# The state of a selective scan is summed by an identity product on TensorE and copied by ScalarE, not added on VectorE

## The chip, the cores and the metric

The kernel runs on one core of a Trainium2 chip. The time is that of the device for one execution, in microseconds, the median of three runs. Times of the profile count from the start of the profiled span.

## The reference

Eight images of 128 channels, 64 by 64, go through a layer with four scans (rows, columns and both in serpentine order) and a depthwise convolution, and then through an attention and an expert layer. What matters here is one scan:

```python
def step(h, inp):
    dA_t, dt_t, x_t, B_t, C_t = inp
    h = dA_t[:, :, None, None] * h + (dt_t[:, :, None] * x_t)[..., None] * B_t[:, None, None, :]
    y = jnp.einsum('bhdn,bn->bhd', h, C_t)
    return (h, y)
```

There are 8 heads of 32 channels and 64 states, in f32, over the 4096 positions of an image, in each of the four branches. Ahead of the scan stand a projection, a causal convolution of four taps with SiLU and a softplus for dt; behind it a skip, a gate, a normalization and an output projection.

## The kernel before

The scan is computed in chunks of 128 positions. A unit is 256 positions of one branch, so two chunks, j = 0 and 1. Units go round the four branches; a group is four units, one for each branch (i = 0 to 3), a loop body is eight units written out (`BU`), and an image has 64 units, so there are 512 units in all and 1024 chunks. Behind the units of an image comes a part without scans (local convolution, normalization, attention, experts), which the change doesn't touch.

Each engine has its own instruction list, written out by hand in a fixed order, and engines wait for each other by counting semaphores. The state of a branch lies in `state[i]`, 128 partitions (two halves of four heads with 64 states each) by 128 columns, in two slots; chunk j reads slot j and writes slot 1 - j.

For a chunk: TensorE forms the decay exponents in `pd` (`decays`, L484 and L488), transposes the convolved inputs into `pt` and multiplies C and B (`turn_and_pair`, L499 and L501). ScalarE copies the B rows to `btok` (`copy_tokens`, L856) and takes the exponential of `pd` into `ebuf` (`decay_exp`, L861). VectorE makes `gm`, the scaled inputs `xd` (L1165) and `mix` (L1177). TensorE multiplies them into the outputs (`outputs`, L568 and L573), and `add_state` (L557) multiplies `btok` with `xd` into columns XS to XS + 128 of the two-bank tile `px`, the part that the chunk adds to the state. Meanwhile GpSimd multiplies the old state by the chunk's whole decay into `hd[j]` (`decay_state`, L372). VectorE then adds `hd[j]` and `px` into the state's other slot (`update_state`, L1183), which frees `px` and lets GpSimd scale the next one.

TensorE's order in unit k: decays and transposes of chunk 1, outputs and add_state of chunk 0, the gate (`gate`, L581), the input projection three units ahead (`project_x`, L460), decays and transposes of the next unit's chunk 0, add_state and outputs of chunk 1, the spread decays (L510), the output projection of the unit before (`project_out`, L531 and L534), and the last third of the input projection. Branch 2 has the projections for dt in addition (L440), branch 3 the cumulated sums (L446 to L453), of which VectorE makes the split sums (`split_sums`, L1081 to L1094) and ScalarE the factors `ec` (L801).

ScalarE's order in unit k: spread exponential (L886), `store_branch` (L876, L879), `copy_bc` (L822 to L827), B rows and exponential of chunk 1, `copy_c` (L837), the tanh of the gate (L913), B rows and exponential of the next unit's chunk 0, `copy_x` (L808 to L815), the square (`square`, L870), for which project_out waits, and the tanh of the convolution (L832).

VectorE's order in unit k: scaled inputs, outputs of the unit before (`take_outputs`, L1141 to L1151), mix, SiLU (L1116), three convolution taps (L1105), scaled inputs and mix of chunk 1, the gate product (L1209), update_state of chunk 0, three taps, update_state of chunk 1, three taps. In branch 2 the steps of a softplus polynomial (L1056) stand between these taps.

Of the kernel before, what the change touches and what calls it, by code (L numbers as in the profile page):

```python
# [18 lines left out]
P = 128  # L19
# [15 lines left out]
HEAD = 4  # L35
# [20 lines left out]
def hybrid_kernel(nc, a):  # L56

    with ExitStack() as ctx:
# [180 lines left out]
        def head_start(eng, guards):  # L239

            for guard in guards:
                eng.sem_inc(guard, HEAD)
# [182 lines left out]
        def _(pe):  # L425
# [38 lines left out]
            with pe.Fori(0, NB) as b:  # L464
# [73 lines left out]
                def body(gg, head):  # L538
# [12 lines left out]
                    def add_state(k, j, m):  # L551
                        pe.wait_ge((xd0_ready, xd1_ready)[j], HEAD + u + k + 1)
                        pe.wait_ge(state_ready, HEAD + m)
                        if j == 0:
                            pe.wait_ge(bc_copied, HEAD + x + k + 3)
                        for half in range(2):
                            ins = mm(px[half * DS:(half + 1) * DS, XS:XS + P], btok[j][:],  # L557
                                     xd[j][:, 1, half * P:(half + 1) * P], start=True, stop=True, skip_group_check=True)
                        ins.then_inc(state_mm, 1)

                    def outputs(k, j, m):
                        pe.wait_ge(mix_ready, HEAD + m + 1)
# [208 lines left out]
        @block.scalar  # L771
        def _(act):
            af = nc.scalar.activation
            head_start(act, (rstd_ready, ln_ready, dt_exp, cum_exp, bc_copied, conv_tanh_ready, ct_ready, btok_ready, ebuf_ready,
                             squared, tz_ready, decay_ready, branch_copied, power_copied, proj_copied, squares_ready, k_ready,
                             q_ready, xst_ready, x_copied, x_tap0, bc_tap0))
            act.wait_ge(weights_in, 16 * len(loads))
# [61 lines left out]
            with act.Fori(0, NB) as b:  # L839
# [42 lines left out]
                def spread_exp(k, n, v_):  # L882
# [2 lines left out]
                    act.wait_ge(y_taken, HEAD + n - 1)  # L885
                    af(decay[k % 2][:].rearrange("c t n -> c (t n)"), pz[:], ACT.Exp).then_inc(decay_ready, 1)  # L886

                def body(gg, head):
                    u, c = act.snap(b * (NG * NBR) + gg * BU), act.snap(b * (NG * NBR * 2) + gg * 2 * BU)
                    x, a_ = act.snap(b * CONVS + gg * BU), act.snap(b * AHEAD + gg * 2 * BU)  # L890
# [5 lines left out]
                    for k in range(BU):  # L896
                        n, m = u + k, c + 2 * k
                        p, i = k // NBR, k % NBR
                        spread_exp(k, n, v_ + k)
                        if k > 1 or not head:  # L900
                            store_branch((k - 2) % NBR, k - 2, n - 2, g2 + (k - 2) // NBR, half_u + (k - 2) // 2)
                        copy_bc(k + 2, (k + 2) % NBR, b, x + k + 2, v_ + k + 2)
                        copy_tokens(1, n, m + 1, a_ + 2 * k + 1)
                        if i == 3:
                            act.wait_ge(hd_ready, HEAD + m - 6)
                            decay_factors(g17 + p + 1, 1 - p)
                        decay_exp(m + 1, a_ + 2 * k + 1)
                        copy_c(k + 1, v_ + k + 1)
                        if i == 2:
                            step_sizes(g17 + p + 1)  # L910
                        act.wait_ge(z_mm, HEAD + n + 1)
                        act.wait_ge(y4_ready, HEAD + n - 1)
                        af(zg[k % 2][:].rearrange("c j d -> c (j d)"), pz[:], ACT.Tanh, scale=0.5).then_inc(tz_ready, 1)  # L913
                        copy_tokens(0, n + 1, m + 2, a_ + 2 * k + 2)
                        decay_exp(m + 2, a_ + 2 * k + 2)
                        copy_x(k + 3, (k + 3) % NBR, xl_ + k + 3, x + k + 3, v_ + k + 3)
                        if k > 0 or not head:
                            square(k - 1, n - 1)
                        conv_tanh(k + 2, x + k + 2, v_ + k + 2)
# [90 lines left out]
        @block.vector  # L1010
        def _(dve):
            v = nc.vector
            head_start(dve, (quarter_ready, dtx_ready, lna_ready, cum_ready, acc_ready, xbc_ready, mix_ready, xd0_ready, xd1_ready, state_ready,
                             gm_ready, y_taken, y4_ready, branch_normed, zg_ready, fused_ready, centered, normed, kv_summed, x2_ready, weighed,
                             out_ready))
            v.memset(xp[:], 0.0)
# [103 lines left out]
            with dve.Fori(0, NB) as b:  # L1120
# [32 lines left out]
                def body(gg, head):  # L1153
# [4 lines left out]
                    def scale_tokens(k, j, m, q):  # L1158
# [3 lines left out]
                        v.tensor_tensor(gm[j][:], pt[:, XT * P:(XT + 1) * P], upto[:], ALU.mult).then_inc(gm_ready, 1)  # L1162
                        dve.wait_ge(wd_ready, HEAD + g17 + p + 1)
                        dve.wait_ge(y_mm, HEAD + m - 1)
                        v.tensor_tensor(  # L1165
                            xd[j][:].rearrange("c q (h d) -> c q h d", h=NH),
                            pt[:, 0:2 * P].rearrange("c (h d) -> c h d", d=HD)
# [4 lines left out]
                    def mix_pairs(j, m, q):  # L1172
# [3 lines left out]
                        dve.wait_ge(y_mm, HEAD + m - 1)  # L1176
                        v.scalar_tensor_tensor(mix[j][:], ebuf[:], 1.0, gm[j][:].unsqueeze(1).broadcast_to([P, NH, P]),  # L1177
                                               ALU.min, ALU.mult).then_inc(mix_ready, 1)

                    def update_state(i, j, m):  # L1180
                        dve.wait_ge(state_mm, HEAD + m + 1)
                        dve.wait_ge(hd_ready, HEAD + m + 1)
                        v.tensor_tensor(state[i][:, 1 - j, :], hd[j], px[:, XS:XS + P], ALU.add).then_inc(state_ready, 1)  # L1183

                    for k in range(BU):
                        n, m = u + k, c + 2 * k
# [19 lines left out]
                        if i == 2:  # L1206
# [2 lines left out]
                        v.scalar_tensor_tensor(zg[k % 2][:].rearrange("c j d -> c (j d)"),  # L1209
                                               zg[k % 2][:].rearrange("c j d -> c (j d)"), 1.0, pz[:],  # L1210
                                               ALU.add, ALU.mult).then_inc(zg_ready, 1)
                        update_state(i, 0, m)
                        for t in range(XT):
                            if i == 2:
                                softplus(g17 + p + 1, 1 - p, 1 + t)
                            convolve(k + 2, (k + 2) % NBR, b, x + k + 2, 2, t)
                        if i == 2:
                            softplus(g17 + p + 1, 1 - p, 4)
                        update_state(i, 1, m + 1)
                        for t in range(XT):  # L1220
                            if i == 2:
                                softplus(g17 + p + 1, 1 - p, 5 + t)
# [303 lines left out]
```

## Time and profile before

| | |
|---|---|
| median of 3 runs | 10828.53 us |
| lowest and highest | 10813.14 and 10832.57 us |
| profiled execution | 10793.02 us |
| its span | 10791.2 us |
| mean granted TensorE clock | 0.867 of full |
| VectorE, TensorE, ScalarE, GpSimd busy | 83%, 80%, 48%, 14% of the span |

A line of the profile gives the engine, the source line, the operation, what it writes and reads, how many there are, and their busy time. PE is TensorE's products, PEld its weight loads, DVE is VectorE, ACT is ScalarE, POOL is GpSimd. An f32 product is issued as two passes, so a count is twice the number of products in the code; the transposes take one. Behind an arrow in brackets stands how long the engine was idle ahead of a row and what ended that; "issue" means that it waited for nothing that the profile shows. Ends of products are modelled, so that starts are the better measure.

### The profile page before, as it was taken

The numbers are of one execution on the slowest core, as the hardware profiler recorded it, in microseconds if no ns is written. First come the engines' busy times: TensorE is split into PE (matmuls) and PEld (weight loads), VectorE is DVE, ScalarE is ACT, GpSimd is POOL, SyncE is SP. The second block draws the span as 40 slices with busy tenths as digits, with TensorE's granted clock in tenths as the row PEclk, the third lists the DMA queues.
The fourth block names the chain that finished last, engine by engine and source line by source line (L and its number), as shares of the span: only waits on it lengthen the run. The fifth ranks groups of instructions, "written<-read, shape, count | busy, mean of one in ns | idle before, by whom it ended". The sixth has DMA issues, their size and how long they took to land.

```text
span 10791.2 us, 219312 instructions
## 1 busy us (share of the span) xinstructions
PE 8659.7 (80%) x65260; PEld 5595.0 (52%) x65260; DVE 8994.7 (83%) x18365; ACT 5144.1 (48%) x12362; POOL 1540.0 (14%) x2514
## 2 busy tenths in 40 slices
PE   6888778887788878888788887788877888778887
PEld 4555355553555535555355553555535555355553
DVE  7888688886888868888688886888868888688886
ACT  4555245552455524555245552455525555255552
POOL 1111111111111111111111111111121111211102
PEclk8888887888888888889888888888888888888888
DMA  0000000000000000000000000000000000000000
GB/s 22 2 2 2 21 5 2 2 2 20 5 2 2 4 19 5 2 2 5 18 5 2 2 5 19 4 2 2 4 20 3 2 2 4 21 3 2 2 4 22
DMA packets 105516, 74.34 MB, mean 7 GB/s; under 512 B 73304, under 2 KB 93536, under 8 KB 103008
## 3 DMA queue, kind: packets, MB, share of 16 engines
q1 hardware_dynamic: 104160, 57.94, 1.9%
q8 instruction: 646, 10.58, 0.4%
q14 instruction: 710, 5.82, 0.2%
HBM read 40.61 MB, written 17.30 MB: 5 GB/s over the span
## 4 chain that ended last, share of the span: by engine, by line
PE 49%; DVE 23%; issue 17%; ACT 9%; DVEq 2%; ACTq 0%; POOL 0%; SPq 0%; DMA 0%; POOLq 0%
PE px L460 7%; PE pz L581 5%; PE px L534 5%; PE pd L484 3%; PE pd L488 3%; PE pt L501 3%; PE px L659 3%; DVE dtp L1056 3%; DVE arena L1105 2%; PE pyy L568 2%; PE px L440 2%; PE pt L499 2%; ACT arena L813 2%; PE px L557 2%; DVE mix L1177 2%
## 5 line engine op out<-in xcount | busy, mean ns | idle before, releaser
L1105 DVE SCALAR_TENSOR_TENSOR arena<-pre,conv_w,arena 128x256 f32<-128x256 f32 x4752 | 2277.2, 520 | 44.2 <-ACT arena L813 35.0
L372 POOL TENSOR_TENSOR arena<-state,ec 128x128 f32<-128x128 f32 x1024 | 557.7, 550 | 7099.9 <-DVE state L1183 7099.9
L1177 DVE SCALAR_TENSOR_TENSOR mix<-ebuf,gm 128x1024 f32<-128x1024 f32 x1024 | 1247.3, 1218 | 18.1 <-ACT ebuf L861 15.7
L460 PE MATMUL px<-ust,w_in 128*128 128x256 f32 x3216 | 1140.8, 475 | 20.4 <-DVE cum L1094 20.4
L861 ACT ACTIVATE ebuf<-pd 128x1024 f32<-128x1024 f32 x1032 | 1051.9, 1019 | 40.0 <-DVE mix L1177 39.9
L488 PEld LDWEIGHTS pd<-cum,sel 96*128 96x128 bf16 x8256 | 749.5, 111 | 512.9 <-issue 266.7
L484 PE MATMUL pd<-minus,cum 128*128 128x512 bf16 x2064 | 928.7, 450 | 101.5 <-issue 101.5
L531 PE MATMUL px<-wide,ones 128*32 128x64 f32 x8192 | 257.0, 250 | 905.3 <-ACT wide L870 905.3
L856 ACT ACTIVATE btok<-pt 128x64 f32<-128x64 f32 x1032 | 230.0, 223 | 1533.5 <-PE pt L501 1533.0
L488 PE MATMUL pd<-cum,sel 96*128 96x128 bf16 x8256 | 922.4, 241 | 0.0
L460 PEld LDWEIGHTS px<-ust,w_in 128*128 128x128 f32 x3216 | 750.6, 238 | 158.8 <-issue 24.8
L568 PE MATMUL pyy<-mix,xd 128*32 128x128 f32 x16384 | 709.8, 295 | 142.9 <-DVE mix L1177 142.9
L534 PE MATMUL px<-wide,w_out 128*128 128x256 f32 x2048 | 791.8, 523 | 0.0
L1209 DVE SCALAR_TENSOR_TENSOR zg<-zg,pz 128x512 f32<-128x512 f32 x512 | 350.5, 685 | 460.7 <-ACT zg L913 460.3
L531 PEld LDWEIGHTS px<-wide,ones 128*32 128x32 f32 x8192 | 174.8, 122 | 1036.0 <-issue 1022.5
L913 ACT ACTIVATE zg<-pz 128x512 f32<-128x512 f32 x512 | 305.6, 597 | 837.6 <-PE pz L581 837.6
L1165 DVE TENSOR_TENSOR xd<-pt,wd 128x512 f32<-128x512 f32 x1024 | 696.3, 680 | 0.0
L581 PE MATMUL pz<-ust,w_in 128*128 128x256 f32 x2048 | 673.7, 458 | 0.0
L557 PE MATMUL px<-xd,btok 128*64 128x128 f32 x4096 | 475.4, 310 | 242.8 <-ACT ec L801 168.6
L499 PE MATMUL pt<-ident,arena 128*128 128x128 f32 x3096 | 582.0, 302 | 35.5 <-DVE arena L1116 33.7
L568 PEld LDWEIGHTS pyy<-mix,xd 128*32 128x32 f32 x16384 | 410.9, 114 | 357.2 <-DVE mix L1177 173.5
L573 PE MATMUL pyy<-arena,state 64*128 64x128 f32 x4096 | 533.8, 339 | 0.0
(247 smaller groups left out, 17327.1 us busy)
## 6 DMA issues: line engine op xcount, KB each, us to landing
arena<-in_x SPq DMA_DIRECT2D x9, 2048.0 KB, 7.7
zg<-in_x SPq DMA_DIRECT2D x64, 256.0 KB, 2.9
out<-br SPq DMA_DIRECT2D x128, 128.0 KB, 1.7
power_dram<-power SPq DMA_DIRECT2D x512, 1.0 KB
mix<-power_dram SPq DMA_DIRECT2D x24, 64.0 KB, 2.2
w_in<-in_w_in SPq DMA_DIRECT2D x1, 1296.0 KB
w_out<-in_w_out SPq DMA_DIRECT2D x4, 128.0 KB
expert_w<-in_expert_w SPq DMA_DIRECT2D x1, 512.0 KB
```

Of the source, the lines that this page charges most:

```text
L460: ins = mm(px[:, t * UT:(t + 1) * UT], w_in[:, i, DIN + t * P:DIN + (t + 1) * P], ust[p][i][:], start=True, stop=True, skip_group_check=True)
L484: mm(pd[:, half * 512:(half + 1) * 512], part, minus[:, r:r + 4, :].unsqueeze(3).broadcast_to([P, 4, 32, 4]), start=True, stop=False, skip ...
L488: ins = mm(pd[:, half * 512 + h * Q:half * 512 + (h + 1) * Q], sel[:, r + h:r + h + 1].broadcast_to([96, P]), part[0:96, :], start=False, ...
L499: nc.tensor.transpose(pt[:, t * P:(t + 1) * P], xbc[k % 2][:, t, j * Q:(j + 1) * Q], ident[:])
L534: ins = mm(px[:, UT:2 * UT], w_out[:, i, t, :], y4[k % 2][:, t, :], start=(t == 0), stop=(t == 1), skip_group_check=True)
L557: ins = mm(px[half * DS:(half + 1) * DS, XS:XS + P], btok[j][:], xd[j][:, 1, half * P:(half + 1) * P], start=True, stop=True, skip_group_c ...
L568: mm(within[(h % 4) * HD:(h % 4 + 1) * HD, h // 4, j * Q:(j + 1) * Q], xd[j][:, 0, h * HD:(h + 1) * HD], mix[j][:, h, :], start=True, stop ...
L581: ins = mm(pz[:, t * UT:(t + 1) * UT], w_in[:, i, t * P:(t + 1) * P], ust[p][i][:], start=True, stop=True, skip_group_check=True)
L861: af(ebuf[:].rearrange("c h t -> c (h t)"), pd[:], ACT.Exp).then_inc(ebuf_ready, 1)
L1105: ins = v.scalar_tensor_tensor(o, pre[k % 2][:, t, r:r + UT], conv_w[:, i, t, r:r + 1], o, ALU.mult, ALU.add)
L1165: v.tensor_tensor(xd[j][:].rearrange("c q (h d) -> c q h d", h=NH), pt[:, 0:2 * P].rearrange("c (h d) -> c h d", d=HD) .unsqueeze(1).broad ...
L1177: v.scalar_tensor_tensor(mix[j][:], ebuf[:], 1.0, gm[j][:].unsqueeze(1).broadcast_to([P, NH, P]), ALU.min, ALU.mult).then_inc(mix_ready, 1)
```

## The change

For each chunk, add_state leaves the sum open and adds a third product to it, the identity matrix with `hd[j]`, so that `px` holds the new state; ahead of it TensorE waits for GpSimd's `hd_ready`. ScalarE copies `px` into the state's other slot (`keep_state`) and raises `state_ready`, for chunk 0 behind the tanh of the gate, for chunk 1 between the exponential and copy_x. VectorE's update_state is gone. In scale_tokens VectorE waits for `state_mm` as well, since nothing else on its list does so any more.

```diff
                         for half in range(2):
-                            ins = mm(px[half * DS:(half + 1) * DS, XS:XS + P], btok[j][:],
-                                     xd[j][:, 1, half * P:(half + 1) * P], start=True, stop=True, skip_group_check=True)
-                        ins.then_inc(state_mm, 1)
+                            mm(px[half * DS:(half + 1) * DS, XS:XS + P], btok[j][:],
+                               xd[j][:, 1, half * P:(half + 1) * P], start=True, stop=False, skip_group_check=True)
+                        pe.wait_ge(hd_ready, HEAD + m + 1)
+                        mm(px[:, XS:XS + P], ident[:], hd[j], start=False, stop=True, skip_group_check=True).then_inc(state_mm, 1)
...
+                def keep_state(i, j, m):
+                    act.wait_ge(state_mm, HEAD + m + 1)
+                    af(state[i][:, 1 - j, :], px[:, XS:XS + P], ACT.Copy).then_inc(state_ready, 1)
...
                         af(zg[k % 2][:].rearrange("c j d -> c (j d)"), pz[:], ACT.Tanh, scale=0.5).then_inc(tz_ready, 1)
+                        keep_state(i, 0, m)
                         copy_tokens(0, n + 1, m + 2, a_ + 2 * k + 2)
                         decay_exp(m + 2, a_ + 2 * k + 2)
+                        keep_state(i, 1, m + 1)
                         copy_x(k + 3, (k + 3) % NBR, xl_ + k + 3, x + k + 3, v_ + k + 3)
...
                         dve.wait_ge(y_mm, HEAD + m - 1)
+                        dve.wait_ge(state_mm, HEAD + m - 1)
                         v.tensor_tensor(
...
-                    def update_state(i, j, m):
-                        dve.wait_ge(state_mm, HEAD + m + 1)
-                        dve.wait_ge(hd_ready, HEAD + m + 1)
-                        v.tensor_tensor(state[i][:, 1 - j, :], hd[j], px[:, XS:XS + P], ALU.add).then_inc(state_ready, 1)
...
-                        update_state(i, 0, m)
...
-                        update_state(i, 1, m + 1)
```

The semaphore `state_ready` moves from VectorE's start list to ScalarE's.

## Rows read from the trace of the kernel before

**Rows 1.** The page: busy time, shares of the chain, GpSimd's scaling of the state.

```profile
PE 8659.7 (80%) x65260; PEld 5595.0 (52%) x65260; DVE 8994.7 (83%) x18365; ACT 5144.1 (48%) x12362; POOL 1540.0 (14%) x2514
...
PE 49%; DVE 23%; issue 17%; ACT 9%; DVEq 2%; ACTq 0%; POOL 0%; SPq 0%; DMA 0%; POOLq 0%
...
L372 POOL TENSOR_TENSOR arena<-state,ec 128x128 f32<-128x128 f32 x1024 | 557.7, 550 | 7099.9 <-DVE state L1183 7099.9
```

**Rows 2.** Windows of the first image's scan: length, busy time by engine, clock, DMA.

```profile
66.00:1099.00 1033.00, 858.79 (x7509) 594.24 (x7510) 908.15 (x1908) 562.14 (x1394) 124.46 (x239) 0.86 0.01 3
```

**Rows 3.** Timeline of VectorE, its gate products of branches 2, 3, 0, 1, 2.

```profile
354.36 0.69 DVE L1209 SCALAR_TENSOR_TENSOR zg<-zg,pz 128x512 f32<-128x512 f32 x1 [3.33 <-ACT zg L913]
...
371.70 0.68 DVE L1209 SCALAR_TENSOR_TENSOR zg<-zg,pz 128x512 f32<-128x512 f32 x1
...
384.03 0.68 DVE L1209 SCALAR_TENSOR_TENSOR zg<-zg,pz 128x512 f32<-128x512 f32 x1
...
397.78 0.69 DVE L1209 SCALAR_TENSOR_TENSOR zg<-zg,pz 128x512 f32<-128x512 f32 x1 [0.49 <-ACT zg L913]
...
415.93 0.69 DVE L1209 SCALAR_TENSOR_TENSOR zg<-zg,pz 128x512 f32<-128x512 f32 x1 [3.25 <-ACT zg L913]
```

**Rows 4.** Chain that ended last, a unit of branch 1: start, length, what.

```profile
454.22 0.49 PE px L531 x16
...
460.41 0.37 PE px L557 x4
...
463.93 0.43 PE pt L501 x2
```

**Rows 5.** Waits of the whole span: total us, times, longest.

```profile
PE px L531 <- ACT wide L870: 905.3, 512, 2.0
...
PE pyy L568 <- DVE mix L1177: 142.9, 189, 3.1
```

**Rows 6.** Timeline of TensorE, rows with a wait.

```profile
259.42 0.64 PE L568 MATMUL pyy<-mix,xd 128*32 128x128 f32 x16 [0.89 <-DVE mix L1177]
...
272.16 0.65 PE L568 MATMUL pyy<-mix,xd 128*32 128x128 f32 x16 [0.54 <-DVE mix L1177]
...
454.22 0.49 PE L531 MATMUL px<-wide,ones 128*32 128x64 f32 x16 [1.96 <-ACT wide L870]
...
491.90 0.65 PE L568 MATMUL pyy<-mix,xd 128*32 128x128 f32 x16 [0.34 <-DVE mix L1177]
...
494.42 0.44 PE L557 MATMUL px<-xd,btok 128*64 128x128 f32 x4 [1.46 <-ACT ec L801]
```

**Rows 7.** Timeline of ScalarE, B rows and exponential in branch 1.

```profile
464.38 0.22 ACT L856 ACTIVATE btok<-pt 128x64 f32<-128x64 f32 x1 [1.90 <-PE pt L501]
464.50 1.02 ACT L861 ACTIVATE ebuf<-pd 128x1024 f32<-128x1024 f32 x1
```

**Rows 8.** Timeline of VectorE, update_state of chunk 0 and what follows, branch 2.

```profile
481.31 0.28 DVE L1183 TENSOR_TENSOR state<-arena,px 128x128 f32<-128x128 f32 x1
481.50 0.22 DVE L1056 SCALAR_TENSOR_TENSOR dtp<-dtp,dte 128x64 f32<-128x64 f32 x1
```

**Rows 9.** Timeline of TensorE's weight loads, chunk 1 of branch 1.

```profile
463.85 0.29 PEld L501 LDWEIGHTS pt<-arena 64*128 64x128 f32 x2 [0.17 <-issue]
464.27 0.20 PEld L557 LDWEIGHTS px<-xd,btok 128*64 128x64 f32 x4
```

**Rows 10.** ScalarE's groups by form, copies out of px: busy us, mean ns, idle.

```profile
L823 ACT ACTIVATE pre<-px 128x256 f32<-128x256 f32 x528 | 197.7, 375 | 0.0
...
L876 ACT ACTIVATE power<-px 128x64 f32<-128x64 f32 x512 | 113.8, 222 | 418.0 <-PE px L534 417.6
```

**Rows 11.** Windows, TensorE alone: length, busy, clock, DMA; the second is part of the first.

```profile
448.74:462.50 13.76, 11.80 (x111) 0.88 0.02 3
454.00:457.00 3.00, 2.78 (x22) 0.58 0.00 0
263.27:276.01 12.74, 10.24 (x111) 1.00 0.02 1
```

More of the change, by code:

```diff
@@ L773, in _ @@
             af = nc.scalar.activation
-            head_start(act, (rstd_ready, ln_ready, dt_exp, cum_exp, bc_copied, conv_tanh_ready, ct_ready, btok_ready, ebuf_ready,
+            head_start(act, (state_ready, rstd_ready, ln_ready, dt_exp, cum_exp, bc_copied, conv_tanh_ready, ct_ready, btok_ready, ebuf_ready,
                              squared, tz_ready, decay_ready, branch_copied, power_copied, proj_copied, squares_ready, k_ready,
@@ L1012, in _ @@
             v = nc.vector
-            head_start(dve, (quarter_ready, dtx_ready, lna_ready, cum_ready, acc_ready, xbc_ready, mix_ready, xd0_ready, xd1_ready, state_ready,
+            head_start(dve, (quarter_ready, dtx_ready, lna_ready, cum_ready, acc_ready, xbc_ready, mix_ready, xd0_ready, xd1_ready,
                              gm_ready, y_taken, y4_ready, branch_normed, zg_ready, fused_ready, centered, normed, kv_summed, x2_ready, weighed,
```

## The prediction

> **What bounds the kernel now.** I read the page first, then the stage windows, then one engine's timeline over several units, then the chain of waits through one unit. The page gives no single bound: VectorE is busy for 83% of the span and TensorE for 80%, and the chain that ended last runs over TensorE for 49%, VectorE for 23% and ScalarE for 9% [rows 1]. In the scan of one image, which holds the whole change, VectorE is busy for 908 of 1033 us and TensorE for 859, at a mean granted clock of 0.86 [rows 2]. The two take turns, so the question is which one ends last in which part of a unit.
>
> A group is four units (branches 0 to 3), and there are 128 groups (8 images of 16). VectorE's gate product, one a unit, marks the time [rows 3]. From branch 2 to 3 it takes 17.34 us (354.36 to 371.70): this is where the softplus and the split sums sit, and VectorE doesn't wait at its end. From 3 to 0 it takes 12.33, from 0 to 1 13.75 with a wait of 0.49 for ScalarE's tanh, from 1 to 2 18.15 with a wait of 3.25. VectorE waits there for something that comes over TensorE.
>
> The chain through the unit of branch 1 names it [rows 4]. ScalarE ends the square (L870), TensorE starts project_out at 454.22, runs without a break through the out projection, the output products, add_state at 460.41, the gate and the next transposes until 464.36, 10.14 us of the unit's 13.76 [rows 4, 11]. In the other 3.6 us ScalarE does the copy of the B rows, the exponential, copy_x and the square, after which TensorE starts the next project_out. So the loop is TensorE and then ScalarE; VectorE is beside it. TensorE stands still before each of the 512 project_outs, 905.3 us in all, 1.8 us each, always for that square [rows 5]. Two things are cheap there: what TensorE does in this pause, and what ScalarE does while it waits for TensorE (1.90 us before the copy of the B rows [rows 7]).
>
> VectorE sets the time in two places: from the gate product of branch 2 to the split sum in branch 3, after which TensorE waits 1.46 us for the exponentials made of it, and where the output products wait for the mixed pairs, 0.89 and 0.54 us in a group in which TensorE ran at the high level of its clock [rows 6].
>
> **The change part by part.** VectorE loses two additions a unit. Each moves its engine by 0.19 us (481.31 to 481.50) [rows 8]. Beside the TensorE and ScalarE loop that buys nothing. It counts from the gate product of branch 2 on: the first saves 0.19; the second stands between two steps of the softplus polynomial, of which the later needs the earlier, so it saves between 0 and 0.19, and I take 0.11. Gain 0.30 us a group, bounds 0.19 and 0.38.
>
> TensorE gains an identity product for each addition, two passes as every f32 product here, with a wait of its own ahead. The nearest row is L501, also a wait and two passes of 128 columns: its weight load stands at 463.85 and the next group's at 464.27, so 0.42 us, of which 0.17 is the engine's own issue [rows 9]. Upper bound outside low clock 0.42; lower bound 0.25, if the wait hides beside the products before it. I take 0.42, since that 0.17 is time in which the engine waited for nothing but its own instructions, which a new wait would bring again. The first of a unit lies on the chain (between 460.41 and the gate). The second follows the last transposes, where ScalarE is already going, and falls into TensorE's 1.8 us pause: nothing, and 0.42 if the pause were gone. What it waits for is early: ScalarE's first state copy follows the tanh by some 0.3 us, GpSimd's scaling takes 0.55 more [rows 1], and that is before the transposes end. GpSimd hears of the state earlier than today, when it waits for VectorE's addition behind the gate product. Nothing else moves, and no DMA is issued.
>
> ScalarE gains two copies of 128 columns out of PSUM. Rows of copies out of PSUM give 222 ns for 64 columns and 375 for 256 [rows 10], so about 0.27; in a row of instructions the next one starts some 0.1 earlier (the 64-column copy takes 0.22, but the exponential starts 0.12 behind it) [rows 7]. Bounds 0.12 and 0.30; I take 0.20. The first copy stands behind the tanh, in ScalarE's 1.90 us wait, and costs nothing there (0.20 without that wait). The second stands between the exponential and copy_x, inside the 3.6 us that TensorE pauses for: behind it are queued copy_x, the square and the conv tanh, and project_out waits for the square. It is on the chain. Its own input, the second add_state, begins at 464.27 and takes 0.37 plus 0.42, to about 465.1 [rows 4, 9]; the exponential before it ends at 465.52 [rows 7], so it does not wait.
>
> The Trainium skill prices the same copy (ScalarE: Activation LUTs, section What ACT_TABLE_LOAD costs): 186 ns plus 0.833 ns a column, with 93 ns of overlap between neighbours, an estimate of 0.20 us for 128 columns. By it the sum below would be the same to 5 us; its 239 and 399 ns for 64 and 256 columns stand some 20 over the rows, and no row here has a plain copy of 128.
>
> The sum for a group. On the chain lie the first identity product of branches 3, 0, 1 and 2: 4 x 0.42 = 1.68. ScalarE's second copy lies on it in branches 3, 0 and 1: 3 x 0.20 = 0.60; in branch 2 it delays project_out, but the next thing that counts is the split sum, and TensorE has the 1.46 us there [rows 6]. VectorE gives back 0.30. Where TensorE waits today for the mixed pairs, the additions first fill that wait. Such waits are 142.9 us in 189 cases; one a group (128) is branch 3's, which lies ahead of the split sum and doesn't count; the other 61 at 0.54 to 0.89 are 33 to 54 us, 0.26 to 0.42 a group, at most 0.77 if branch 3's were only 0.34 [rows 5, 6]. I take 0.40. Net 1.68 + 0.60 - 0.30 - 0.40 = 1.58 us a group, over 128 groups 202 us. The profiled execution took 10793.0 us (span 10791.2), so 10995; the median of the runs is 10828.5, 0.33% above it, and 202 on that is 11030, my forecast, 1.9% slower. The low ends of all terms give 1.00 + 0.36 - 0.38 - 0.77 = 0.21, 27 us; the high ends, with 0.50 for an identity product that falls partly into low clock, give 2.00 + 0.90 - 0.19 - 0.26 = 2.45, 314 us.
>
> **Rivals.** First, the products are cheap: with the wait hidden, 4 x 0.25 in place of 1.68 gives 0.90 a group, 115 us, 10944. Against it speaks the 0.17 us of issue behind the wait [rows 9]. The Trainium skill points the same way (TensorE: Matmul & The Clock Gate, section Back-to-back issue gap): a steady stream of weight loads and 128-column products runs at about 81 ns each, an estimate of 0.16 for two, with which the sum would be 0.54 a group, 69 us. It is a stream without waits, which this is not.
>
> Second, the other side: the clock. In branch 1 of one group TensorE stood still, and from 454 to 457 its clock was 0.58 of full, mostly the lower of its levels, 1.2 against 2.4 GHz; that unit took 13.76 us, while another with 1.00 throughout took 12.74 [rows 11]. The second identity product shortens the pause before project_out, from 1.96 [rows 6] to some 1.74 (it begins 0.42 later and ends 0.20 later). Should that be enough to keep the high level, such a unit takes 12.74 - 0.54 + 0.62 = 12.82, 0.94 less than 13.76, in three stretches a group 361 us at most; some stretches have the high level already, so about 200 less than today: 10630. Against the forecast each such stretch is 13.76 + 0.62 - 12.82 = 1.56 shorter, so it decides once some 130 of the 384 stretches (202 by 1.56) go from low to high. Against it: the pause shrinks by a ninth only, and the stage's 0.86 says that low stretches are the rule. The page on TensorE just named (section Why this matters for your kernels) says to keep the engine continuously busy to hold the high rate; the rows agree in kind.
>
> Third, the clock goes the other way: units now at 12.74 turn into 13.76 ones, as the longer unit shifts the pauses. 0.2 of 384 stretches by 1.0 is another 77 us and more, 11110 to 11200.
>
> Fourth, VectorE is the bound nearly everywhere, and both additions count: 1024 x 0.19 is 195 us less, 10634. For it, 83% busy. Against it, its waits at every gate product of branches 1 and 2 in the low-clock group [rows 3].
>
> **How the numbers follow.** Forecast 0.65, cheap products 0.15, lower clock 0.06, higher clock 0.07, VectorE everywhere 0.03, and 0.04 that hidden places swallow all but 0.2%, which is about what a measurement of this kernel tells from no change. Faster 0.10, same 0.04, slower 0.86. The range takes the forecast's terms to their high ends and the cheap case with some room below: 10890 to 11150.
>
> **What the profile after would show.** Right: weight loads of an identity product from L557's neighbour, 0.42 from the first to the gate's in quiet units; the unit of branch 0 to 1 at 14.3 to 14.4 us in place of 13.75; branch 2 to 3 at about 17.0; the pause before project_out at 1.7; GpSimd waiting for ScalarE. Wrong: a unit that stays under 13.8, a granted clock that leaves 0.85 to 0.88, the second identity product waiting for GpSimd, or ScalarE's second copy waiting for TensorE.

## The result, and the profile after

The changed kernel takes 11077.7 us (median of 4 runs, 11051.1 to 11095.7); the kernel before, run beside it, takes 10820.8 (10788.5 to 10832.6). The ratio is 1.024, 95% interval 1.0207 to 1.0273: 2.4% slower. The profiled execution took 11051.1 us, its span is 258.1 longer than before's.

The page of after, in the lines of [rows 1]:

```profile
PE 9096.0 (82%) x67308; PEld 5934.0 (54%) x67308; DVE 8807.6 (80%) x17341; ACT 5328.6 (48%) x13386; POOL 1501.6 (14%) x2514
...
PE 51%; DVE 21%; issue 14%; ACT 11%; DVEq 2%; ACTq 0%; POOL 0%; SPq 0%; DMA 0%; POOLq 0%
...
L891 ACT ACTIVATE state<-px 128x128 f32<-128x128 f32 x1024 | 284.0, 277 | 0.0
```

TensorE has 436 us more, VectorE 187 less, ScalarE 185 more. The copy never waits (0.0 us idle ahead of 1024). The window of [rows 2] in after, at a clock of 0.85 for 0.86:

```profile
66.00:1099.00 1033.00, 880.77 (x7700) 621.40 (x7700) 863.01 (x1767) 575.96 (x1509) 119.42 (x239) 0.85 0.01 2
```

Waits of after, beside [rows 5]:

```profile
POOL arena L372 <- ACT state L891: 7354.9, 512, 21.8
...
PE px L531 <- ACT wide L871: 851.9, 512, 1.7
...
DVE zg L1212 <- ACT zg L918: 679.8, 365, 4.5
```

The pause before project_out is 851.9/512 = 1.66 us, for 1.77. The wait for the mixed pairs, 142.9 us in 189 cases before, is 46.1 in 44. VectorE waits more often for the tanh: 365 times against 270 (460.3 us).

VectorE's gate products of after, branches 3, 0, 1 ([rows 3] has them of before), and further on 3, 0, 1 across the jump at the end of a loop body:

```profile
186.26 0.68 DVE L1212 SCALAR_TENSOR_TENSOR zg<-zg,pz 128x512 f32<-128x512 f32 x1
199.24 0.69 DVE L1212 SCALAR_TENSOR_TENSOR zg<-zg,pz 128x512 f32<-128x512 f32 x1 [0.63 <-ACT zg L918]
213.29 0.69 DVE L1212 SCALAR_TENSOR_TENSOR zg<-zg,pz 128x512 f32<-128x512 f32 x1 [0.72 <-ACT zg L918]
...
310.11 0.69 DVE L1212 SCALAR_TENSOR_TENSOR zg<-zg,pz 128x512 f32<-128x512 f32 x1
331.86 0.69 DVE L1212 SCALAR_TENSOR_TENSOR zg<-zg,pz 128x512 f32<-128x512 f32 x1 [2.74 <-ACT zg L918]
346.04 0.69 DVE L1212 SCALAR_TENSOR_TENSOR zg<-zg,pz 128x512 f32<-128x512 f32 x1 [0.72 <-ACT zg L918]
```

Branch 3 to 0 takes 12.98 us in the first three rows and 21.75 in the last three: between two loop bodies something else counts. So I measured all stretches between gate products of the eight images and sorted them by their place in the body of eight units. Means in us, over 56 stretches each (48 across the jump); "scans" is the sum from the first to the last gate product of the eight images:

```
stretch that ends at unit  0 (jump)   1     2     3   |   4     5     6     7   | scans
before                     16.59  13.53 17.52 17.39   | 12.67 13.36 17.25 17.44 | 7905
after                      19.45  14.45 17.86 16.88   | 12.97 13.81 17.76 17.20 | 8135
```

Of the 258 us, 230 lie here. The group away from the jump (units 4 to 7) got 1.02 us longer, the group behind it 3.61. TensorE's timeline of after behind a jump shows why:

```profile
321.70 0.60 PE L484 MATMUL pd<-minus,cum 128*128 128x512 bf16 x1 [2.61 <-issue]
322.10 0.63 PE L488 MATMUL pd<-cum,sel 96*128 96x128 bf16 x4
322.52 0.63 PE L484 MATMUL pd<-minus,cum 128*128 128x512 bf16 x1
322.95 0.63 PE L488 MATMUL pd<-cum,sel 96*128 96x128 bf16 x4
324.82 0.90 PE L499 MATMUL pt<-ident,arena 128*128 128x128 f32 x3 [1.23 <-issue]
```

and the same place before:

```profile
317.57 0.39 PE L484 MATMUL pd<-minus,cum 128*128 128x512 bf16 x1 [2.57 <-issue]
317.79 0.50 PE L488 MATMUL pd<-cum,sel 96*128 96x128 bf16 x4
318.09 0.63 PE L484 MATMUL pd<-minus,cum 128*128 128x512 bf16 x1
318.52 0.63 PE L488 MATMUL pd<-cum,sel 96*128 96x128 bf16 x4
318.95 0.84 PE L499 MATMUL pt<-ident,arena 128*128 128x128 f32 x3
```

Both stop at the jump. After stops a second time some twenty instructions later, at the transposes: behind every one of the 48 jumps, 1.68 us in the mean; before never does. The edit added 16 products ahead of the loop on TensorE's list, as 32 passes and 32 weight loads 64 instructions (their waits add none), so the loop's head moved from instruction 2157 to 2221.

### The profile page after: what moved, and what is told of

Read it like the earlier page. It is cut to its first block, busy times and chain, and to the rows that moved or that the text cites. A ratio compares the mean times of both kernels' runs of the same rounds, so it can differ in the third digit from the quotient of the medians.

```text
span 11049.3 us, 222448 instructions
## 1 busy us (share of the span) xinstructions
PE 9096.0 (82%) x67308; PEld 5934.0 (54%) x67308; DVE 8807.6 (80%) x17341; ACT 5328.6 (48%) x13386; POOL 1501.6 (14%) x2514
## 4 chain that ended last, share of the span: by engine, by line
PE 51%; DVE 21%; issue 14%; ACT 11%; DVEq 2%; ACTq 0%; POOL 0%; SPq 0%; DMA 0%; POOLq 0%
PE px L460 7%; PE px L534 5%; PE pz L582 4%; PE pd L484 3%; PE pd L488 3%; DVE dtp L1063 3%; PE pt L501 3%; PE px L660 3%; PE pyy L569 3%; PE px L440 2%; PE pt L499 2%; ACT ebuf L862 2%; PE px L560 2%; DVE arena L1112 2%; PE px L557 2%
## 5 line engine op out<-in xcount | busy, mean ns | idle before, releaser
L1112 DVE SCALAR_TENSOR_TENSOR arena<-pre,conv_w,arena 128x256 f32<-128x256 f32 x4752 | 2226.5, 513 | 67.1 <-ACT arena L814 35.0
L488 PEld LDWEIGHTS pd<-cum,sel 96*128 96x128 bf16 x8256 | 723.1, 108 | 493.9 <-issue 235.7
L531 PE MATMUL px<-wide,ones 128*32 128x64 f32 x8192 | 263.4, 256 | 851.9 <-ACT wide L871 851.9
L484 PE MATMUL pd<-minus,cum 128*128 128x512 bf16 x2064 | 902.9, 437 | 74.6 <-issue 74.6
L534 PE MATMUL px<-wide,w_out 128*128 128x256 f32 x2048 | 903.7, 586 | 0.0
L488 PE MATMUL pd<-cum,sel 96*128 96x128 bf16 x8256 | 887.8, 235 | 0.0
L460 PEld LDWEIGHTS px<-ust,w_in 128*128 128x128 f32 x3216 | 779.7, 247 | 174.2 <-issue 24.8
L569 PE MATMUL pyy<-mix,xd 128*32 128x128 f32 x16384 | 726.7, 300 | 47.6 <-DVE mix L1185 46.1
L499 PE MATMUL pt<-ident,arena 128*128 128x128 f32 x3096 | 551.4, 290 | 116.3 <-DVE arena L1123 77.7
L582 PE MATMUL pz<-ust,w_in 128*128 128x256 f32 x2048 | 596.7, 419 | 0.0
L534 PEld LDWEIGHTS px<-wide,w_out 128*128 128x128 f32 x2048 | 502.0, 270 | 130.0 <-issue 35.7
```

The lines of the kernel that those rows point to most:

```text
L460: ins = mm(px[:, t * UT:(t + 1) * UT], w_in[:, i, DIN + t * P:DIN + (t + 1) * P], ust[p][i][:], start=True, stop=True, skip_group_check=True)
L484: mm(pd[:, half * 512:(half + 1) * 512], part, minus[:, r:r + 4, :].unsqueeze(3).broadcast_to([P, 4, 32, 4]), start=True, stop=False, skip ...
L488: ins = mm(pd[:, half * 512 + h * Q:half * 512 + (h + 1) * Q], sel[:, r + h:r + h + 1].broadcast_to([96, P]), part[0:96, :], start=False, ...
L499: nc.tensor.transpose(pt[:, t * P:(t + 1) * P], xbc[k % 2][:, t, j * Q:(j + 1) * Q], ident[:])
L534: ins = mm(px[:, UT:2 * UT], w_out[:, i, t, :], y4[k % 2][:, t, :], start=(t == 0), stop=(t == 1), skip_group_check=True)
L569: mm(within[(h % 4) * HD:(h % 4 + 1) * HD, h // 4, j * Q:(j + 1) * Q], xd[j][:, 0, h * HD:(h + 1) * HD], mix[j][:, h, :], start=True, stop ...
```

## The experiments

Below, "head" is the place of the loop's head on TensorE's list, as the trace counts its instructions, past a multiple of 256 (before 109, after 173). Only the differences between kernels are sure: where the chip's own blocks of code begin, no run shows. It was moved by waits ahead of all work, which are always fulfilled:

```diff
             pe.wait_ge(weights_in, 16 * len(loads))
+            for _ in range(64):
+                pe.wait_ge(weights_in, 16 * len(loads))
```

Two waits make one instruction, so 64 move the head by 32. The filled kernels, further below, have 40 more instructions in each body, so also ahead of the loop. Every result stands in one table. "Stop 1" is the mean idle time at the jump, "stop 2" how many of the 48 bodies stop again at the transposes, "jump" the stretch across it, "0-3" and "4-7" the sums of the stretches that end at these units. Ratios are to the kernel before, run beside it. The stretches come from one execution of each kernel; executions of the kernel before lie up to 105 us apart (10736 to 10841), which is 0.8 us a group, so small differences of stretches are weak.

```
                    head stop1 stop2 jump   0-3   4-7   scans clock median us ratio [95%]
before              109  2.11   0  16.59  65.03  60.72  7905  .867
before_shift64      173  2.38  48  18.84  68.24  60.33  8020  .861  10918.5  1.0109 [1.0073, 1.0144]
before_shift96      205  2.24   0  16.35  64.81  60.65  7884  .867  10813.6  0.9995 [0.9974, 1.0017]
before_shift128     237  2.66   0  16.85  65.64  60.29  7900  .868  10831.8  1.0042 [1.0014, 1.0071]
after               173  1.55  48  19.45  68.64  61.74  8135  .856  11077.7  1.0240 [1.0207, 1.0273]
after_shift32       205  1.02   0  14.78  61.90  62.39  7831  .876  10728.8  0.9933 [0.9905, 0.9961]
after_late_copy     205  1.70   0  15.44  62.62  60.38  7717  .884  10656.2  0.9855 [0.9814, 0.9896]
only_chunk0         205  1.93   0  16.62  64.84  61.81  7935  .861  10861.0  1.0049 [1.0029, 1.0069]
chunk1_late         205  3.01   0  17.11  64.84  61.48  7910  .875  10802.1  1.0001 [0.9978, 1.0024]
before_fill8        213  3.04   0  17.99  66.28  60.30  7941  .868  10799.0  0.9995 [0.9971, 1.0020]
before_fill         213  2.99   0  19.17  65.03  57.86  7665  .897  10601.8  0.9816 [0.9770, 0.9862]
before_fill_pad176  237  2.44   0  18.33  64.77  57.75  7655  .894  10594.8  0.9815 [0.9771, 0.9859]
after_fill          213  2.40   0  17.98  64.17  58.63  7673  .905  10576.7  0.9799 [0.9755, 0.9843]
after_late_fill     213  2.52   0  18.43  64.05  58.47  7649  .901  10575.0  0.9790 [0.9745, 0.9835]
```

**The place of the loop's head.** Does after lose by its work, or by where its loop now lies? after_shift32 is after with 64 such waits, before_shift64 the kernel before with 128, which puts its head where after's is. Then two more places of the kernel before, 192 and 256 waits:

> The kernel after, with 32 more instructions on TensorE's list, executed once at the start: waits on a semaphore that is already met, so that its loop over bodies begins 32 instructions later. Nothing else differs. Theory A (place of the code): of the 258 us that the changed kernel's profiled execution is longer, about 17 of 26 us an image lie in the six gate products from branch 3 to 0 that span the jump back of the loop (16.59 us before, 19.48 after), where TensorE stands a second time, some 20 instructions behind the loop's head, for 1.2 to 2.3 us. That is code coming late, and it depends on where the head lies. Moved by 32 the second stop is gone, and the kernel takes 90 to 140 us less than the changed one: 10940 to 10990. Theory B (the change itself makes the jump dearer, by its longer chain): the second stop stays, 11060 to 11100.

> The kernel before, with 64 more instructions on TensorE's list at the start, as waits that are already met, which puts the head of its loop where the changed kernel has it (sixteen identity products ahead of it, at two passes and two weight loads each, are 64 instructions). No part of the change is in it. Theory A: TensorE now stands a second time behind each jump back, as in the changed kernel, and the kernel is 70 to 130 us slower than before, a ratio of 1.006 to 1.012. Theory B: same time as before, within 0.2%.

> The kernel before, with 96 more instructions on TensorE's list at the start: the head of the loop lies where the first of these kernels has it. Theory A: no second stop, the time is that of before or up to 0.5% less, since more code stands ready behind the jump. Theory B: same time as before. This is the base for all comparisons at one place of the head.

> The kernel before, with 128 more instructions on TensorE's list at the start. Moved by 96, its six loop jumps still cost 15.92 us a stretch from branch 3 to 0 against 14.34 in the changed kernel at the same head, with 2.5 us stops behind half of the jumps. Theory A2 (where the loop ends counts too): that loop ended late in a block of code, and 32 further on it doesn't: stretches of 14.3 to 14.9, about 50 x 1.3 is 65 us less than before, 10720 to 10760. Rival (the stops depend on the change, on its shorter VectorE list for one): still 15.5 or more, the time of before.

Moving the head of after by 32 instructions took 349 us off its median, 3.0% by the ratios, where 90 to 140 us were expected, and left it 0.7% faster than the kernel before. Putting the head of the kernel before at after's place cost it 1.1%, as expected, and brought the second stop in all 48 bodies; here in TensorE's timeline of before_shift64:

```profile
587.43 0.61 PE L486 MATMUL pd<-minus,cum 128*128 128x512 bf16 x1 [2.26 <-issue]
587.83 0.63 PE L490 MATMUL pd<-cum,sel 96*128 96x128 bf16 x4
588.26 0.63 PE L486 MATMUL pd<-minus,cum 128*128 128x512 bf16 x1
588.69 0.63 PE L490 MATMUL pd<-cum,sel 96*128 96x128 bf16 x4
590.52 0.90 PE L501 MATMUL pt<-ident,arena 128*128 128x128 f32 x3 [1.20 <-issue]
```

and after_shift32 behind a jump, with a short first stop and no second:

```profile
321.83 0.39 PE L486 MATMUL pd<-minus,cum 128*128 128x512 bf16 x1 [0.84 <-issue]
322.05 0.39 PE L490 MATMUL pd<-cum,sel 96*128 96x128 bf16 x4
322.28 0.38 PE L486 MATMUL pd<-minus,cum 128*128 128x512 bf16 x1
322.50 0.39 PE L490 MATMUL pd<-cum,sel 96*128 96x128 bf16 x4
322.72 0.50 PE L501 MATMUL pt<-ident,arena 128*128 128x128 f32 x3
```

The second stop occurs with the head at 173, in both kernels, and at none of the four other places (109, 205, 213, 237). before_shift128 gained nothing from its place: 10720 to 10760 were expected, and its rival held. From before to before_shift64 the span grows by 127.2 us, from that to after by 130.9; the ratios say the same, 1.1% and 1.3%. Taken in this order about half of the loss is the place, and the change costs the other half at that place. The two don't simply add: from 205 to 173 the kernel before loses 107 us of span and the changed one 290.

The Trainium skill (Runtime: NRT & Kernel Launch, section Instruction fetch mechanics) has instructions fetched ahead in order, in blocks of 256, and a taken branch that leaves the fetched window wait for the block of its target. The rows agree in kind: the stop at the jump is in every kernel, and a block's edge some 24 instructions behind the head would make a second one. But by the count used here the next multiple of 256 lies 83 instructions behind a head at 173, so the blocks would have to begin elsewhere than this count does. That the second stop is such an edge is argued from the places and not shown: no run shows the fetch, and none moved the head by a whole 256 to see the stop come back.

The stop also costs the clock of the unit behind it. Of the 56 stretches that end at unit 1, 26 are under 13 us before, 3 in before_shift64, none in after, 43 in after_shift32. The windows of TensorE over one each, in after and after_shift32:

```profile
331.86:346.04 14.18, 12.46 (x115) 0.88 0.01 1
```

```profile
327.47:339.81 12.34, 10.62 (x115) 1.00 0.02 1
```

115 passes each, 12.46 us busy against 10.62: the low level of the clock, 1.2 in place of 2.4 GHz, in a part of the stretch.

What the place doesn't explain: the first stop. At 205 it is 2.24 us in before_shift96 and 1.02 in after_shift32, and 1.70, 1.93 and 3.01 in three other kernels. after_shift32 gains 2.91 against before_shift96 in the group behind the jump, by which it beats the kernel before. The shorter first stop is 1.22 of it directly, 0.67 are in the unit behind it and 0.61 in the stretch from branch 2 to 3. Why the first stop is shorter stays open.

**ScalarE's second copy off the chain.** after_late_copy is after_shift32 with the copy of chunk 1 behind the square:

```diff
                         decay_exp(m + 2, a_ + 2 * k + 2)
-                        keep_state(i, 1, m + 1)
                         copy_x(k + 3, (k + 3) % NBR, xl_ + k + 3, x + k + 3, v_ + k + 3)
                         if k > 0 or not head:
                             square(k - 1, n - 1)
+                        keep_state(i, 1, m + 1)
                         conv_tanh(k + 2, x + k + 2, v_ + k + 2)
```

> The first of these kernels, with ScalarE's state copy of chunk 1 behind the square in place of ahead of copy_x. Theory of the prediction (TensorE and ScalarE are the loop, and this copy is a link in it): in units of branches 3, 0 and 1 the stretch shrinks by what the copy takes there, 0.16 us by the trace of after (L862 to L809 1.21 us, in place of 1.05), so 3 x 0.16 x 128 is 61 us less than the first of these kernels, 40 to 70. Rival (the copy hides beside something else, or the later state holds up TensorE's next chunk): no change, or slower.

It is 73 us or 0.7% below after_shift32 with the same head, a little over the 40 to 70 expected, and its group away from the jump 2.01 us shorter. The copy's own price there was taken as 0.60 a group and measures 0.48 (below); the rest went along with the pause before project_out, 766.0/512 = 1.50 us for 1.66, and with the clock, 0.884 for 0.876.

**Each chunk alone.** only_chunk0 makes the edit for chunk 0 alone (VectorE still adds chunk 1); chunk1_late for chunk 1 alone, its copy behind the square. Both have the head at 205.

```diff
-                                     xd[j][:, 1, half * P:(half + 1) * P], start=True, stop=True, skip_group_check=True)
+                                     xd[j][:, 1, half * P:(half + 1) * P], start=True, stop=(j != 0), skip_group_check=True)
+                        if j == 0:
+                            pe.wait_ge(hd_ready, HEAD + m + 1)
+                            ins = mm(px[:, XS:XS + P], ident[:], hd[j], start=False, stop=True, skip_group_check=True)
```

> The change for chunk 0 alone: identity product in the first add_state and ScalarE's copy behind the tanh; chunk 1 is added by VectorE as before. Padded to the head of the loop of the changed kernel moved by 32. By the prediction's price (0.42 for each product on the chain, 0.40 of cover) a group gains 4 x 0.42 - 0.19 - 0.40 = 1.09, 140 us over the kernel before at a good place. By the price in the trace after (start of L557 to start of L460 1.56 us in place of 1.34, so 0.22 a product): 4 x 0.22 - 0.19 - 0.40 = 0.29, 37 us over it.

> The change for chunk 1 alone, with ScalarE's copy behind the square; chunk 0 is added by VectorE as before. Padded to the head of the loop of the changed kernel moved by 32. Nothing of it lies on the loop of TensorE and ScalarE: the product falls into TensorE's pause, the copy behind the square. VectorE loses one addition a unit. If the chain were all, this is at or under the changed kernel with the late copy, 10580 to 10660, since that one still has the product of chunk 0 on the chain. Rival: VectorE's two additions are what pays, and half of them gives about half of the gain, 10690 to 10740.

Away from the jump chunk 0 alone costs 1.16 us a group against before_shift96, chunk 1 alone 0.83, though its product was to fall into a pause and its copy behind the square. Both together cost 1.74, and with the late copy -0.27. The unfilled kernels before differ by 0.43 among themselves (60.29 to 60.72), so 1.16 and 1.74 are clear of that and 0.83 hardly is. The prices don't add; how many stretches run at the high clock changes with each, but that this is the reason isn't shown. In time only_chunk0 is 47 us above before_shift96, near the 37 expected from a price of 0.22 a product and far from the 140 from 0.42. chunk1_late missed both of its expectations: it is level with the kernel before, where 10580 to 10660 or 10690 to 10740 were expected. These two runs don't split the price by chunk.

**The clock.** If the pause before project_out sets the clock, filling it should pay with no change to the state at all. before_fill adds to the kernel before a product that nobody reads, two passes of 512 columns, ahead of project_out; before_fill8 has the same instructions with 8 columns.

```diff
                         spread_decays(k + 1)
+                        pe.wait_ge(ebuf_ready, HEAD + a_ + 2 * k + 3)
+                        mm(pd[:, 0:512], ident[:], w_in[:, 0, 0:512], start=True, stop=True, skip_group_check=True)
```

> The kernel before, with one more product in each unit of which nobody reads the result: identity by 512 columns of weights in f32, into a bank of pd that is overwritten afterwards, just ahead of project_out, where TensorE stands still 1.25 to 1.96 us for ScalarE's square. About 0.85 us at full clock. 96 instructions of padding at the start put the loop's head near that of the other shifted kernels. Theory of the clock (the pause lets the granted clock fall behind it, and the shorter pause of the changed kernel is what brings some units to the high level): more units at 12.3 to 12.8 us in place of 13.75, mean clock over 0.88, 100 to 250 us less than the kernel before. Rival (the product is only work, in a pause that is long enough, and the clock stays as it is): the time of the shifted kernel before, or up to 50 us more.

> The kernel before with the same added instructions as before_fill, but a product of 8 columns instead of 512, so that nearly no work is added to TensorE in its pause before the output projection. Theory A (before_fill won its 1.8% because the added work keeps TensorE's granted clock up): the clock stays at about 0.867, the stretch from branch 1 to 2 at 17.3 to 17.7 us and the time at 10780 to 10850. Theory B (the gain came from where the added instructions put the rest of the program): the time is that of before_fill, about 10600, with a clock of about 0.89.

The 1024 added passes took 1.8% off the time, with 8 columns nothing, at the same place of the head. So it is the work in the pause, not the place or the instructions. Windows over one stretch from branch 1 to 2, in before_fill8 and before_fill:

```profile
280.00:298.20 18.20, 16.35 (x138) 0.81 0.01 2
```

```profile
513.04:527.34 14.30, 13.20 (x132) 1.00 0.01 2
```

TensorE's wait ahead of project_out in before_fill is 528.4/512 = 1.03 us for 1.77, and the clock of the whole 0.897.

> before_fill with the head of the loop moved 24 instructions further on TensorE's list. Theory A (TensorE's stops behind the loop's jump depend on where the head lies, and the two effects add): the stretches across the jump fall from 18.7 to 15 to 16 us, 40 to 48 of them, so 100 to 170 us less than before_fill, about 10430 to 10500. Rival: the stops there have another cause, and the time stays at 10600 within 20 us.

Its head stands 24 further, and the rival held: 10594.8. The stretch across the jump stays at 18.3 us (19.2 in before_fill; 15 to 16 were expected), with every first stop between 2.08 and 2.85. It isn't the place alone: with the head at 237 too, before_shift128 has 16.85 across the jump. Why the filled kernels are slower there stays open.

> The changed kernel with the 512-column product that nobody reads ahead of the output projection. Theory A (two separate costs, the clock and the stops behind the jump): the clock rises to 0.89 or more, the stretch from branch 1 to 2 falls from 18.0 to 15.0 to 15.5 us (384 pauses, 128 such stretches, some 300 us), and since the added instructions lie behind the loop's head only the stops behind the jump stay: 10700 to 10800. If the added instructions also take the second stop away, 10500 to 10600. Rival (in the changed kernel TensorE is already busy enough there and the filling only delays the projection): 11050 or more.

> The changed kernel with ScalarE's copy of the state moved behind the copy of x (as in after_late_copy, 10656) and the same unread product. If the gains add: after_late_copy less what filling brings at a clock that is already 0.884, 60 to 200 us, so 10450 to 10600, faster than both kernels. Rival: the late copy had already raised the clock where filling would, and the added product costs its own time: 10650 to 10720.

Filling takes 501 us off after: its second stop is gone with the place (head at 213), which was the condition for 10500 to 10600, and the clock is 0.905. The stretches from branch 1 to 2 fell to 16.6 and 16.0 us and not to 15.0 to 15.5. At the high clock and with one place of the head, the kernel before and the changed one differ by 0.2% (10601.8 and 10576.7, 0.9816 and 0.9799, with intervals that overlap nearly wholly), though away from the jump the change still costs 0.77 a group. after_late_fill is the fastest median, 10575.0, and beats both kernels; after_fill is level with it: the late copy adds nothing once the pause is filled. Added gains of 60 to 200 us over after_late_copy were expected and 81 came.

## Why the prediction was right, and where it failed

The forecast was 11030 and the range 10890 to 11150; it came to 11077.7, slower, as 0.86 of the chance had it. The sum of 202 us for the change and the 258 measured look close, but they are not the same quantity: a change worth 131 us at after's place of the head, and 127 us that the prediction had no term for. The 131 are nearer to the 115 of the rival with cheap products than to the 202. That the total comes within 48 us of the forecast is luck.

**The identity product: 0.42 taken, 0.22 measured on the chain.** TensorE's timeline of after, where the factors of a group have just come, and the same place before:

```profile
439.06 0.44 PE L557 MATMUL px<-xd,btok 128*64 128x128 f32 x4 [1.49 <-ACT ec L802]
439.43 0.49 PE L560 MATMUL px<-arena,ident 128*128 128x128 f32 x2
439.75 1.03 PE L582 MATMUL pz<-ust,w_in 128*128 128x256 f32 x4
440.62 1.03 PE L460 MATMUL px<-ust,w_in 128*128 128x256 f32 x4
```

```profile
429.65 0.44 PE L557 MATMUL px<-xd,btok 128*64 128x128 f32 x4 [1.46 <-ACT ec L801]
430.02 1.13 PE L581 MATMUL pz<-ust,w_in 128*128 128x256 f32 x4
430.99 0.81 PE L460 MATMUL px<-ust,w_in 128*128 128x256 f32 x3
```

From add_state to the input projection it is 1.56 us against 1.34. The product moves the gate by 0.32, and the gate itself takes 0.10 less to its successor. So it is over the scans: the median is 1.56 in 319 units at the high clock, 1.34 in 312 before, and at the low clock 2.92 against 2.49, so 0.43. The weight loads of the same two places, before and after, show where the issue of [rows 9] went:

```profile
430.02 0.73 PEld L581 LDWEIGHTS pz<-ust,w_in 128*128 128x128 f32 x4 [0.17 <-issue]
```

```profile
439.42 0.30 PEld L560 LDWEIGHTS px<-arena,ident 128*128 128x128 f32 x2 [0.17 <-issue]
439.64 0.73 PEld L582 LDWEIGHTS pz<-ust,w_in 128*128 128x128 f32 x4
```

So the 0.17 did come with the product's load, but the gate's load had one before and has none now. For the first product of a unit the cheap rival had the right size, a little below its own 0.25. The second product, which stands ahead of the output products, took just what was forecast for such a product:

```profile
443.57 0.49 PE L560 MATMUL px<-arena,ident 128*128 128x128 f32 x2
443.99 0.65 PE L569 MATMUL pyy<-mix,xd 128*32 128x128 f32 x16
```

In all 512 units the output products start 0.79 behind add_state, for 0.37 before: 0.42. The row taken was right for this place, which the prediction had off the chain, and wrong for the one that it counted. Why the same product costs 0.22 here and 0.42 there, no run shows.

**ScalarE's copy: 0.20 taken, 0.16 measured.** ScalarE's timeline of after:

```profile
443.43 1.02 ACT L862 ACTIVATE ebuf<-pd 128x1024 f32<-128x1024 f32 x1
444.34 0.28 ACT L891 ACTIVATE state<-px 128x128 f32<-128x128 f32 x1
444.64 0.21 ACT L809 ACTIVATE pre<-past 128x6 f32<-128x6 f32 x1
```

From the exponential to copy_x 1.21 us, for 1.05 before (464.50 [rows 7] to 465.55). Its mean duration of 277 ns is the 0.27 that was read out of [rows 10], and it waited for nothing, as forecast.

**VectorE gives back 0.30: 0.42 measured**, above the upper bound of 0.38. Over all 128 groups the stretch from branch 2 to 3 fell from 17.44 to 17.02, the predicted 17.0; away from the jump it fell by 0.24 only. In one group about half of it is lost again: from the gate product of branch 3 to ScalarE's copy of the B rows it was 0.41 (371.70 to 372.11) and is 0.64 (186.26 to 186.90), and VectorE then waits 0.63 for the tanh where it waited for nothing.

**The cover of 0.40.** The wait for the mixed pairs fell by 96.8 us, 0.76 a group, which is the upper bound of 0.77; how much of that was on the path the runs don't tell. With 0.40 kept, the sum of the measured terms is 0.88 + 0.48 - 0.42 - 0.40 = 0.54, or 0.72 with VectorE's 0.24 away from the jump, and there after shows 1.02, or 1.74 with the head at 205, against the forecast's 1.58. The rest is not in the terms. Part of it may be the clock, at whose low level the product costs 0.43: of the 56 stretches that end at unit 5, 17 were near 12.8 us before and 8 near 12.2 after, while the others went from some 13.75 to 14.0 to 14.2, up by less than the 0.62 forecast.

**The step that failed** is one that isn't in the prediction: "nothing else moves". The loop's head moved on TensorE's list, and 127 us with it. At another place the same change even gains: with the head at 205 the span of the changed kernel is 10759.3 us against 10811.3, since behind the jump it gets back more than it costs elsewhere. So the sign that was forecast is that of this place, and "slower" is right for the kernel as it stands, not for the change as such. The mark of 0.42 from the identity's load to the gate's failed: 0.22 (439.42 to 439.64). The mark "a unit that stays under 13.8" for wrong came out in part: 8 units took about 12.2 us, and the low ones 14.0 to 14.2 where 14.3 to 14.4 was forecast.

**The rivals.** The higher clock did not come with the change at its own place (0.856): away from the jump, shortening the pause from 1.77 to 1.66 us was not enough. With the head at 205 it is 0.876 for 0.867, by the units behind the jump. But its mechanism is real, and shortening it to 1.03 with work in it gave 0.897 and 1.8%. The lower clock, third, is in part what happened behind the jump; before_shift64, which has the second stop and not the longer unit, shows it too. VectorE everywhere is out: its additions gave 0.42 a group and not 1.5 (1024 x 0.19 over 128 groups). The other marks held: the pause at 1.66 (1.7), GpSimd waiting for ScalarE, a clock within 0.85 to 0.88, the identity products waiting for GpSimd in only 12 cases of 1024, 2.1 us in all.

## What to carry to other kernels

An edit to a long hand-written list moves a loop's head, and that alone made -3.0% (after to after_shift32) or +1.1% (before to before_shift64) here: compare two versions at several places of the head, by stretches split into those across the jump and those away from it. The same product with a wait ahead cost 0.22 us in one place and 0.42 in another of the same unit: take its price from rows with the same neighbours, and give it a range. Where TensorE pauses for another engine at a lowered clock, work that nobody reads can pay, if it ends before the awaited result comes.

## What the runs showed of the hardware

- The second stop behind a taken branch: 1.55 and 1.68 us in the mean, in 48 of 48 bodies with the head at 173, none in 12 kernels with it at 109, 205, 213 or 237. The first stop is in all, its means between 1.02 and 3.04 us, and does not follow the place alone.
- The granted clock went from 0.867 to 0.897 by filling a pause of 1.8 us that recurs once a unit. The Trainium skill (TensorE: Matmul & The Clock Gate, section Why this matters for your kernels) advises to keep the engine continuously busy to hold the full rate; these runs agree in kind.
- An f32 product in two passes of 128 columns with a wait ahead moved what followed by 0.22 us ahead of the gate (0.43 at the low clock) and by 0.42 ahead of the output products, in 512 of 512 units.
